# A style-modulated attention and a conditioned linear layer: which engine issues the load of x for the steps

## The chip, the core and the metric

The kernel runs on one core of a Trainium2 chip. The metric is the time of one execution on the device in microseconds. In float32 throughout; the products with 128x512 tiles are made from high and low parts in a rounded float32 form, three matmuls for each product.

## What is computed

```python
def modulated_linear(x, s, aff_w, aff_b, w, b):
    style = s @ aff_w.T + aff_b
    w_mod = w[None, :, :] * style[:, None, :]
    demod = jax.lax.rsqrt(jnp.sum(w_mod * w_mod, axis=2) + EPS)
    w_mod = w_mod * demod[:, :, None]
    return jnp.einsum('bni,boi->bno', x, w_mod) + b

def _L0_cond_ref(x, s, ...):                    # x: 64 x 128 x 512, s: 64 x 256
    kx = modulated_linear(x, s, k_aff_w, k_aff_b, k_w, k_b).reshape(B, N, H, D)   # 16 heads of 32
    q = k = v = kx
    scores = jnp.einsum('bnhd,bnjd->bnhj', q, k) / math.sqrt(D)
    A = jax.nn.softmax(scores, axis=-1)
    out = jnp.einsum('bnhj,bnjd->bnhd', A, v).reshape(B, N, F)
    return modulated_linear(out, s, o_aff_w, o_aff_b, o_w, o_b)

def _L1_cond_ref(x, mu, W_dec, b_dec, V):
    U = (mu @ W_dec + b_dec).reshape(B, IN_DIM + 1, K)                            # K = 30
    param = jnp.einsum('bik,kj->bij', U, V)
    return jnp.einsum('bsd,bde->bse', x, param[:, :-1, :]) + param[:, -1, :][:, None, :]

x = x + _L0_cond_ref(x, cond_512, ...)
x = x + _L1_cond_ref(x, cond_512, ...)
```

The attention is one over the 16 heads of each token, not over tokens.

## The kernel before

The 64 samples are worked through in 16 groups (`T`) of four samples (`Q`), 512 tokens each. A prologue on each engine loads and turns the two weight matrices, makes the per-sample factors, works out U for all samples and stores it to `u_scratch` in DRAM. Then `steps` (L220) writes out 17 steps. Step t does the scores and the softmax of group t, the K projection of group t + 1 and the output projection and second layer of group t - 1, and it turns x of group t + 2. So three groups are in flight.

The buffers that matter here:

- `xtok_v`, the x of one group as it lies in DRAM, 128 tokens by 4 samples by 512, 1 MB. It is the same memory as `pr`, in which the probabilities of the softmax stand. So the next x may land there only when VectorE has turned the probabilities into `turned` (L1085, semaphore `dve_turned`).
- `kn`, K by feature; `kq`, the same K with a head's 32 features on the partitions, for the scores; `kp`, K padded and arranged for the matmuls of the scores; `bds` (`k_diag`), four copies of `kp` on the diagonal of a block matrix.
- `aq`, `an`: the attention's result in the two layouts. `aq` is the same memory as `kn`.

DMAs change the layout between partitions. In each step there are sixteen moves of K from `kn` to `kq` of 64 KB, four placements of `kp` into `bds` of 256 KB, and sixteen moves of the result from `aq` to `an` of 64 KB. They are shared out between two issuing engines: SyncE (SP) issues nine moves of K (L297, `KS = 9`), two placements (L309) and eight moves of the result (L319); GpSimd (POOL) issues seven moves of K (L372), two placements (L379) and eight moves of the result (L389). Each engine issues in the order of its code, and an instruction that waits holds up all behind it.

In the order of SyncE's code a step is: the nine moves of K, when ScalarE has finished K of the next group (`act_k`, L798) and VectorE has read the old `kq` (`dve_kp`); the load of x of group t + 2 (L302), when `pr` is free (`dve_turned`) and the x before has been turned (`pe_t`); two placements, when VectorE has copied `kq` into `kp` (L1131, which waits for all sixteen moves); the moves of the result; the load of U for the second layer (L323); and the four stores of the output (L327). GpSimd's code has the moves of K, the placements and the moves of the result.

On TensorE a step is: the scores (L563), which wait for the placements of the step before (`k_placed`, `k_placed_pool`); the turning of V (L573); the K projection (L463); the output projection (L612); the probabilities times V (L635); the turning of three of the four tiles of the new x (L540, function `turn_x`, which waits for the load); U times x (L646); x turned back for the residual (L656); the second layer's product (L665); and the last tile of x (L540). In step 0 the parts that belong to an earlier group are missing.

The profile says Wp and Gp for the two halves of PSUM, and `arena` for all the buffers above, which are cut from one tensor.

Of the kernel before, what the change touches and what calls it, by code (L numbers as in the profile page):

```python
# [5 lines left out]
def cond_resid_kernel(  # L6
# [45 lines left out]
    Q = 4  # L52
    T = B // Q
# [15 lines left out]
    with ctx:  # L69
# [3 lines left out]
        def sem(name):  # L73
            return ctx.enter_context(nc.semaphore(name))
# [35 lines left out]
        xtok_v = xtok.rearrange("p (q f) -> p q f", q=Q)  # L110
# [84 lines left out]
        pe_u, act_u, pe_ut, dve_u, dve_pad = (  # L195
            sem(n) for n in ("pe_u", "act_u", "pe_ut", "dve_u", "dve_pad"))

        x_in = sem("x_in")
        u_in = sem("u_in")
        k0_moved, cleared_p = sem("k0_moved"), sem("cleared_p")  # L200
        k_moved, k_moved_pool = sem("k_moved"), sem("k_moved_pool")
# [37 lines left out]
        def chunk_before(n):  # L239

            return max((k for k in range(n) if place(k) == place(n)), default=None)
# [8 lines left out]
        def group(a, part, col):  # L250

            return a[D * part:D * (part + 1), TOK * col:TOK * (col + 1)]
# [3 lines left out]
        @block.sync  # L256
        def _(sp):

            sp.dma_start(cond_sb, cond[:, :]).then_inc(ld_cond, 16)
            for w, a in enumerate((k_aff_w, o_aff_w)):  # L260
                sp.dma_start(aff_in[:, w], a.rearrange("(t p) s -> p t s", p=P)).then_inc(ld_aff, 16)
            for w, a in enumerate((k_aff_b, o_aff_b)):
                sp.dma_start(aff_b[:, w, :], a.rearrange("(t p) -> p t", p=P),
                             allow_slow_non_contiguous=True).then_inc(ld_small, 16)
            for w, a in enumerate((k_w, o_w)):
                sp.dma_start(w_in[w], a.rearrange("(t p) i -> p t i", p=P)).then_inc(ld_w[w], 16)
            for w, a in enumerate((k_b, o_b)):
                sp.dma_start(bias[:, w, :], a.rearrange("(t p) -> p t", p=P),
                             allow_slow_non_contiguous=True).then_inc(ld_bias, 16)
            for n in range(2 * CH):  # L270
                pair, ch = n // CH, n % CH
                if chunk_before(n) is not None:
                    sp.wait_ge(pe_u, chunk_before(n) + 1)
                src = W_dec[:, 2 * pair * P * K:2 * (pair + 1) * P * K].rearrange("(m p) (h c) -> p m h c", p=P, h=2)
                for m in range(ST):
                    sp.dma_start(wc[place(n)][:, m], src[:, m, :, ch * CC:(ch + 1) * CC]).then_inc(ld_wc[place(n)], 16)
                if n == 3:
                    sp.dma_start(xtok_v, x[0:Q].rearrange("q n f -> n q f")).then_inc(x_in, 16)
                if n == 13:

                    sp.wait_ge(pe_t, 4)
                    sp.dma_start(xtok_v, x[Q:2 * Q].rearrange("q n f -> n q f")).then_inc(x_in, 16)

            for it in range(KT):
                sp.wait_ge(dve_u, 16 * (it // 2 + 1))
                sp.dma_start(u_dram[:, :, it, :, :].rearrange("t p q k -> p t q k"), us[it]).then_inc(st_u[it // 2], 16)
            for pair in range(2):
                sp.wait_ge(st_u[pair], 32)

            def body(t, r, nxt, cur, prev):  # L290
                if nxt:

                    sp.wait_ge(act_k, 4 * (t + 2))
                    sp.wait_ge(dve_kp, t + 1)
                    for n in range(KS):
                        k, q = n // Q, n % Q
                        sp.dma_start(group(kq, q, k), group(kn, k, q)).then_inc(k_moved, 16)  # L297
                if t < T - 2:

                    sp.wait_ge(dve_turned, 2 * (t + 1))  # L300
                    sp.wait_ge(pe_t, 4 * (t + 2))
                    sp.dma_start(xtok_v, x[Q * (t + 2):Q * (t + 3)].rearrange("q n f -> n q f")).then_inc(x_in, 16)  # L302
                if nxt:

                    sp.wait_ge(pe_s, 4 * (t + 1))
                    sp.wait_ge(dve_kp, t + 2)
                    for q in range(2):
                        p = slice(32 * q, 32 * (q + 1))
                        sp.dma_start(bds[p, q, :], kp[p, :, :, :].rearrange("p g c e -> p (g c e)"))\  # L309
                          .then_inc(k_placed, 16)  # L310
                if cur:

                    sp.wait_ge(act_aq, 4 * (t + 1))
                    if prev:
                        sp.wait_ge(act_ahi, 4 * t)
                        sp.wait_ge(dve_alo, 4 * t)
                    for n in range(AS):
                        k, q = n // Q, n % Q
                        sp.dma_start(group(an, k, q), group(aq, q, k)).then_inc(a_moved, 16)  # L319

                    if prev:
                        sp.wait_ge(pe_z, t)
                    sp.dma_start(ust[:, :, :, :], u_dram[t]).then_inc(u_in, 16)  # L323
                if prev:
                    for b in range(Q):
                        y_there(sp, t - 1, b)
                        sp.dma_start(out[Q * (t - 1) + b], yb_v[:, b, :]).then_inc(stored[b], 16)  # L327

            steps(sp, body)
            for b in range(Q):  # L330
                sp.wait_ge(stored[b], 16 * T)

        @block.gpsimd
        def _(pool):

            pool.memset(ident[:, :], 0.0).then_inc(cleared_ident, 1)
            pool.wait_ge(cleared_ident, 1)
            pool.affine_select(out=ident[:, :], in_=ident[:, :], compare_op=ALU.not_equal, fill=1.0, base=0,
                               pattern=[[-1, P]], channel_multiplier=1).then_inc(made_ident, 1)

            pool.memset(wlast[:, :, :], 0.0).then_inc(padded, 1)
            pool.memset(blast[:, :], 0.0).then_inc(padded, 1)
            pool.memset(v_rep, 0.0).then_inc(padded, 1)
            pool.wait_ge(padded, 3)
            pool.dma_start(wlast[:, :, 0:K], W_dec[:, F * K:(F + 1) * K].rearrange("(m p) k -> p m k", p=P))\
                .then_inc(ld_v, 16)
            pool.dma_start(bdec[:, :, :], b_dec[0:F * K].rearrange("(t p k) -> p t k", p=P, k=K)).then_inc(ld_v, 16)
            for q in range(Q):
                pool.dma_start(blast[KP * q:KP * q + K, :], b_dec[F * K:(F + 1) * K].rearrange("(k a) -> k a", a=1))\
                    .then_inc(ld_v, 16)  # L350
                pool.dma_start(v_rep[KP * q:KP * q + K, :], V[:, :]).then_inc(ld_v, 16)

            pool.memset(k_diag[:, 0:4096], 0.0).then_inc(zeroed, 1)
            pool.wait_ge(pe_w, 8)
            pool.memset(k_diag[:, 4096:8192], 0.0).then_inc(zeroed, 1)

            pool.wait_ge(act_k, 4)
            for k in range(4):
                for q in range(Q):
                    pool.dma_start(group(kq, q, k), group(kn, k, q)).then_inc(k0_moved, 16)  # L360

            pool.wait_ge(pe_u, 2 * CH)
            pool.memset(p_diag, 0.0).then_inc(cleared_p, 1)

            def body(t, r, nxt, cur, prev):
                if nxt:

                    pool.wait_ge(act_k, 4 * (t + 2))
                    pool.wait_ge(dve_kp, t + 1)
                    for n in range(KS, 16):  # L370
                        k, q = n // Q, n % Q
                        pool.dma_start(group(kq, q, k), group(kn, k, q)).then_inc(k_moved_pool, 16)  # L372
                if nxt:

                    pool.wait_ge(pe_s, 4 * (t + 1))
                    pool.wait_ge(dve_kp, t + 2)
                    for q in range(2, Q):
                        p = slice(32 * q, 32 * (q + 1))
                        pool.dma_start(bds[p, q, :], kp[p, :, :, :].rearrange("p g c e -> p (g c e)"))\  # L379
                            .then_inc(k_placed_pool, 16)  # L380
                if cur:

                    pool.wait_ge(act_aq, 4 * (t + 1))
                    if prev:
                        pool.wait_ge(act_ahi, 4 * t)
                        pool.wait_ge(dve_alo, 4 * t)
                    for n in range(AS, 16):
                        k, q = n // Q, n % Q
                        pool.dma_start(group(an, k, q), group(aq, q, k)).then_inc(a_moved_pool, 16)  # L389

            steps(pool, body)

        @block.tensor
        def _(pe):
# [132 lines left out]
            def body(t, r, nxt, cur, prev):  # L527
                def turn_x(n, tiles):

                    pe.wait_ge(x_in, 16 * (n + 1))  # L530
                    for i in tiles:
                        if n == 1:
                            pe.wait_ge(act_u, 2 * CH)
# [648 lines left out]
```

## Time and profile before

| | us |
|---|---|
| three runs | 723.73, 725.74, 732.39 |
| their median | 725.74 |
| the profiled execution | 728.91 |
| its span, first to last instruction | 727.1 |
| TensorE busy | 667.5 (92% of the span) |
| VectorE busy | 542.6 (75%) |
| ScalarE busy | 489.8 (67%) |
| GpSimd busy | 167.9 (23%) |

The mean granted clock of TensorE was 0.968 of full speed. Steps 0 to 15 begin some 37 us apart. PE is TensorE, PEld its weight loads, DVE VectorE, ACT ScalarE, POOL GpSimd, SP SyncE; SPq is SyncE's issuing. L372 is line 372 of the kernel before. Times in a timeline count from the start of the span. What stands in brackets at a row's end is the idle time of the engine before it, and what ended it. The numbers of lines above the change in the code are the same before and after; between the place on SyncE and the one on GpSimd they are five lower after, and from `turn_x` on three higher.

### The profile page before, as it was taken

The numbers are of one execution on the slowest core, as the hardware profiler recorded it, in microseconds if no ns is written. First come the engines' busy times: TensorE is split into PE (matmuls) and PEld (weight loads), VectorE is DVE, ScalarE is ACT, GpSimd is POOL, SyncE is SP. The second block draws the span as 40 slices with busy tenths as digits, with TensorE's granted clock in tenths as the row PEclk, the third lists the DMA queues.
The fourth block names the chain that finished last, engine by engine and source line by source line (L and its number), as shares of the span: only waits on it lengthen the run. The fifth ranks groups of instructions, "written<-read, shape, count | busy, mean of one in ns | idle before, by whom it ended". The sixth has DMA issues, their size and how long they took to land.

```text
span 727.1 us, 19048 instructions
## 1 busy us (share of the span) xinstructions
PE 667.5 (92%) x7582; PEld 557.7 (77%) x7582; DVE 542.6 (75%) x1246; ACT 489.8 (67%) x1154; POOL 167.9 (23%) x301
## 2 busy tenths in 40 slices
PE   5899767699999999999999999999999999998866
PEld 5577465588878888888888878888888888887655
DVE  1245377297979797979888888889797979796943
ACT  4455236486868686878687877787778778693540
POOL 5104030304040404040312231222222222222020
PEclk9789999799999999999999999999999999999889
DMA  8976950807182727363545445463627272816041
GB/s 227 351 217 184 337 155 5 233 20 229 70 228 79 214 92 201 107 186 121 176 130 164 143 143 165 124 183 109 198 81 225 67 240 59 248 52 187 11 132 58
DMA packets 73816, 111.77 MB, mean 154 GB/s; under 512 B 14196, under 2 KB 39876, under 8 KB 71808
## 3 DMA queue, kind: packets, MB, share of 16 engines
q1 hardware_dynamic: 64000, 86.02, 38.0%
q0 software_dynamic: 9728, 24.54, 12.9%
q8 instruction: 60, 0.98, 0.6%
q14 instruction: 28, 0.23, 0.1%
HBM read 40.26 MB, written 20.97 MB: 84 GB/s over the span
## 4 chain that ended last, share of the span: by engine, by line
PE 66%; DMA 12%; ACT 9%; SPq 9%; issue 2%; DVE 1%; DVEq 0%; POOL 0%; ACTq 0%; POOLq 0%
PE Wp L463 22%; PE Wp L612 16%; PE Gp L563 8%; SPq L297 5%; DMA arena<-in_x_dram 5%; PE Gp L635 5%; PE Wp L573 4%; ACT hi L768 3%; DMA u_scratch<-arena 3%; ACT arena L798 3%; PE Wp L540 3%; PE Wp L646 2%; DMA arena<-in_L_cond_W_dec_dram 2%; PE Wp L426 2%; PE Gp L656 2%
## 5 line engine op out<-in xcount | busy, mean ns | idle before, releaser
L372 POOL DMA_DIRECT2D arena<-arena x105 | 61.7, 596 | 323.0 <-ACT arena L798 322.8
L612 PE MATMUL Wp<-hi,w_hi 128*128 128x512 f32 x256 | 101.9, 398 | 12.1 <-DVE lo L1033 6.8
L1015 DVE SCALAR_TENSOR_TENSOR lo<-Wp,par,hi 128x128 fp32r<-128x128 f32 x240 | 65.8, 344 | 62.1 <-ACT hi L768 62.1
L612 PE MATMUL Wp<-lo,w_hi 128*128 128x512 f32 x256 | 101.4, 396 | 0.0
L798 ACT ACTIVATE arena<-Wp,bias,par 128x128 f32<-128x128 f32 x240 | 87.9, 454 | 19.6 <-PE Wp L463 19.6
L612 PE MATMUL Wp<-hi,w_lo 128*128 128x512 f32 x256 | 101.1, 395 | 0.0
L463 PE MATMUL Wp<-hi,w_hi 128*128 128x512 f32 x240 | 95.5, 398 | 3.7 <-ACT arena L792 3.7
L463 PE MATMUL Wp<-lo,w_hi 128*128 128x512 f32 x240 | 94.2, 393 | 0.0
L463 PE MATMUL Wp<-hi,w_lo 128*128 128x512 f32 x240 | 94.2, 392 | 0.0
L1033 DVE SCALAR_TENSOR_TENSOR lo<-arena,par,hi 128x128 fp32r<-128x128 f32 x256 | 71.5, 348 | 21.0 <-ACT hi L821 20.9
L862 ACT ACTIVATE arena<-Gp 128x512 f32<-128x512 f32 x64 | 37.9, 598 | 73.1 <-PE Gp L635 67.5
L821 ACT ACTIVATE hi<-arena,par 128x128 fp32r<-128x128 f32 x256 | 81.5, 401 | 5.4 <-DMA arena<-arena 3.5
L768 ACT ACTIVATE hi<-Wp,par 128x128 fp32r<-128x128 f32 x240 | 66.5, 386 | 18.6 <-PE Wp L540 18.3
L389 POOL DMA_DIRECT2D arena<-arena x128 | 62.7, 498 | 56.7 <-ACT arena L862 46.9
L1115 DVE SCALAR_TENSOR_TENSOR arena<-Wp,par,arena 128x128 f32<-128x128 f32 x256 | 69.0, 344 | 7.3 <-PE Wp L612 6.8
L851 ACT ACTIVATE arena<-arena 32x1024 f32<-32x1024 f32 x62 | 65.4, 1057 | 6.7 <-DVE arena L1085 5.6
L612 PEld LDWEIGHTS Wp<-hi,w_hi 128*128 128x128 f32 x256 | 49.1, 192 | 22.9 <-ACT hi L821 12.7
L635 PE MATMUL Gp<-arena 128*32 128x128 f32 x2048 | 60.9, 278 | 3.5 <-ACT arena L851 3.5
L563 PE MATMUL Gp<-arena,kp 128*32 128x128 f32 x2048 | 59.7, 273 | 4.5 <-ACT arena L887 3.8
L635 PEld LDWEIGHTS Gp<-arena 128*32 128x32 f32 x2048 | 56.6, 112 | 9.1 <-issue 9.1
L563 PEld LDWEIGHTS Gp<-arena,kp 128*32 128x32 f32 x2048 | 55.6, 110 | 8.2 <-issue 8.2
L612 PEld LDWEIGHTS Wp<-hi,w_lo 128*128 128x128 f32 x256 | 49.2, 192 | 10.4
(107 smaller groups left out, 1138.4 us busy)
## 6 DMA issues: line engine op xcount, KB each, us to landing
arena<-arena SPq DMA_DIRECT2D x263, 64.0 KB, 2.6
arena<-in_x_dram SPq DMA_DIRECT2D x16, 1024.0 KB, 5.7
out_dram<-arena SPq DMA_DIRECT2D x64, 256.0 KB, 4.3
arena<-arena POOLq DMA_DIRECT2D x249, 64.0 KB, 2.7
arena<-in_L_cond_W_dec_dram SPq DMA_DIRECT2D x64, 240.0 KB, 6.5
arena<-kp SPq DMA_DIRECT2D x30, 256.0 KB, 5.0
arena<-kp POOLq DMA_DIRECT2D x30, 256.0 KB, 5.5
u_scratch<-arena SPq DMA_DIRECT2D x4, 1024.0 KB, 9.3
```

The source lines that it names most:

```text
L389: pool.dma_start(group(an, k, q), group(aq, q, k)).then_inc(a_moved_pool, 16)
L463: last = pe.matmul(bank(m), a[w][:, i, m * P:(m + 1) * P], b[:, i, :], start=(i == 0 and n == 0), stop=(i == KT - 1 and n == 2))
L563: last = pe.matmul(g_bank(j)[32 * c:32 * (c + 1), (g % 4) * P:(g % 4 + 1) * P], kp[:, g, c, :], bd_scores[:, :, g, c, :], start=True, stop ...
L612: last = pe.matmul(w_bank(m), a[1][:, i, m * P:(m + 1) * P], b[:, i, :], start=(i == 0 and n == 0), stop=(i == KT - 1 and n == 2))
L635: last = pe.matmul(g_bank(j)[32 * q:32 * (q + 1), (g % 4) * P:(g % 4 + 1) * P], v_v[:, g, q, :], bd_probs[:, :, g, q, :], start=True, stop ...
L768: last = act.activation(hi[:, i, q * N:(q + 1) * N], w_bank(i)[:, q * N:(q + 1) * N], ACT.Copy, scale=factor(n, SK, i, q))
L798: last = act.activation(kn_v[:, m, q, :], w_bank(m)[:, q * N:(q + 1) * N], ACT.Identity, bias=bias[:, 0, m:m + 1], scale=factor(t + 1, DK, ...
L821: last = act.activation(hi[:, i, q * N:(q + 1) * N], an_v[:, i, q, :], ACT.Copy, scale=factor(t - 1, SO, i, q))
L851: last = act.activation(bdp[p, q, c], turned[p, c], ACT.Copy)
L1015: last = dve.scalar_tensor_tensor(out=lo[:, i, c], in0=w_bank(i)[:, c], scalar=factor(n, SK, i, q), in1=hi[:, i, c].bitcast(f32), op0=ALU. ...
L1033: last = dve.scalar_tensor_tensor(out=lo[:, i, c], in0=an_v[:, i, q, :], scalar=factor(t - 1, SO, i, q), in1=hi[:, i, c].bitcast(f32), op0 ...
L1115: last = dve.scalar_tensor_tensor(out=x1, in0=w_bank(m)[:, q * N:(q + 1) * N], scalar=factor(t - 1, DO, m, q), in1=x1, op0=ALU.mult, op1=A ...
```

## The change

The load of x of group t + 2 is taken out of SyncE's code and put into GpSimd's, behind GpSimd's seven moves of K and ahead of its placements, with the same two waits. Since another engine now issues it, it counts on a semaphore of its own, `x_in_pool`. The loads of the first two groups stay in SyncE's prologue and on `x_in`.

```diff
-        x_in = sem("x_in")
+        x_in, x_in_pool = sem("x_in"), sem("x_in_pool")
...
                         sp.dma_start(group(kq, q, k), group(kn, k, q)).then_inc(k_moved, 16)
-                if t < T - 2:
-
-                    sp.wait_ge(dve_turned, 2 * (t + 1))
-                    sp.wait_ge(pe_t, 4 * (t + 2))
-                    sp.dma_start(xtok_v, x[Q * (t + 2):Q * (t + 3)].rearrange("q n f -> n q f")).then_inc(x_in, 16)
                 if nxt:
...
                         pool.dma_start(group(kq, q, k), group(kn, k, q)).then_inc(k_moved_pool, 16)
+                if t < T - 2:
+
+                    pool.wait_ge(dve_turned, 2 * (t + 1))
+                    pool.wait_ge(pe_t, 4 * (t + 2))
+                    pool.dma_start(xtok_v, x[Q * (t + 2):Q * (t + 3)].rearrange("q n f -> n q f")).then_inc(x_in_pool, 16)
                 if nxt:
...
                 def turn_x(n, tiles):
 
-                    pe.wait_ge(x_in, 16 * (n + 1))
+                    if n < 2:
+                        pe.wait_ge(x_in, 16 * (n + 1))
+                    else:
+                        pe.wait_ge(x_in_pool, 16 * (n - 1))
```

SyncE in one step of the kernel before, from the last stores of a step on. In these rows `in_x_dram` is x, 32x512 a move of K (L297) or of the result (L319), and 32x2048 a placement:

```order
L327 DMA out_dram<-arena 128x512 [waits dve_y] x3
L297 DMA arena<-arena 32x512 [waits dve_kp,act_k]
L297 DMA arena<-arena 32x512 x8
L302 DMA arena<-in_x_dram 128x4x512 [waits pe_t,dve_turned]
L309 DMA arena<-kp 32x2048 [waits dve_kp,pe_s]
```

The same place after the change:

```order
L322 DMA out_dram<-arena 128x512 [waits dve_y] x3
L297 DMA arena<-arena 32x512 [waits dve_kp,act_k]
L297 DMA arena<-arena 32x512 x8
L304 DMA arena<-kp 32x2048 [waits dve_kp,pe_s]
L304 DMA arena<-kp 32x2048
```

The load is gone from between the moves and the placements; nothing else on SyncE has moved.

GpSimd in one step of the kernel before (L372 the moves of K, L379 the placements, L389 the moves of the result):

```order
L372 DMA arena<-arena 32x512 [waits dve_kp,act_k]
L372 DMA arena<-arena 32x512 x6
L379 DMA arena<-kp 32x2048 [waits dve_kp,pe_s]
L379 DMA arena<-kp 32x2048
L389 DMA arena<-arena 32x512 [waits dve_alo,act_ahi,act_aq]
```

And after it (L367 are now the moves of K, and L372 is the load of x):

```order
L367 DMA arena<-arena 32x512 [waits dve_kp,act_k]
L367 DMA arena<-arena 32x512 x6
L372 DMA arena<-in_x_dram 128x4x512 [waits pe_t,dve_turned]
L379 DMA arena<-kp 32x2048 [waits dve_kp,pe_s]
L379 DMA arena<-kp 32x2048
L389 DMA arena<-arena 32x512 [waits dve_alo,act_ahi,act_aq]
```

The load stands behind seven moves where it stood behind nine, and ahead of GpSimd's placements where it stood ahead of SyncE's.

## Rows read from the trace of the kernel before

**Rows 1.** waits of TensorE (line waited for: total us, times, longest us)

```profile
PE Wp L540 <- DMA arena<-in_x_dram: 9.8, 6, 6.2
...
PE Gp L563 <- ACT arena L887: 3.8, 14, 0.8
```

**Rows 2.** timeline of TensorE in two steps (start us, us, line, [idle before])

```profile
245.13 3.70 PE L635 MATMUL Gp<-arena 128*32 128x128 f32 x128
...
248.76 1.53 PE L540 MATMUL Wp<-ident,arena 128*128 128x128 f32 x12
...
282.24 3.70 PE L635 MATMUL Gp<-arena 128*32 128x128 f32 x128
...
286.25 1.53 PE L540 MATMUL Wp<-ident,arena 128*128 128x128 f32 x12 [0.30 <-DMA arena<-in_x_dram]
...
292.40 3.70 PE L563 MATMUL Gp<-arena,kp 128*32 128x128 f32 x128 [0.23 <-ACT arena L887]
```

**Rows 3.** windows, step to step (window, us, busy times, granted clock, DMA share, GB/s)

```profile
237.08:274.19 37.11, 36.89 (x445) 31.30 (x444) 31.78 (x75) 28.98 (x69) 9.05 (x17) 1.00 0.49 150
...
423.17:461.40 38.23, 36.92 (x445) 31.30 (x444) 31.81 (x75) 28.98 (x69) 9.05 (x17) 1.00 0.49 146
...
sum 486.86, PE 480.21 PEld 407.03 DVE 413.19 ACT 376.69 POOL 117.88; mean PE 36.94 PEld 31.31 DVE 31.78 ACT 28.98 POOL 9.07
```

**Rows 4.** timeline of SyncE, three steps

```profile
237.08 5.59 SPq L297 DMA_DIRECT2D arena<-arena  x9
...
274.19 6.11 SPq L297 DMA_DIRECT2D arena<-arena  x9
...
280.42 0.51 SPq L302 DMA_DIRECT2D arena<-in_x_dram  x1
...
423.17 6.73 SPq L297 DMA_DIRECT2D arena<-arena  x9
```

**Rows 5.** timeline of GpSimd, two steps

```profile
237.34 4.16 POOL L372 DMA_DIRECT2D arena<-arena  x7 [21.39 <-ACT arena L798]
...
274.45 4.15 POOL L372 DMA_DIRECT2D arena<-arena  x7 [20.76 <-ACT arena L798]
...
284.11 0.98 POOL L379 DMA_DIRECT2D arena<-kp  x2 [5.51 <-DVE kp L1131]
```

**Rows 6.** timeline of VectorE in the second of these steps

```profile
273.02 2.36 DVE L1085 STREAM_TRANSPOSE arena<-arena 128x1024 f32<-128x1024 f32 x2
...
276.42 2.78 DVE L1109 COPY arena<-arena 32x1024 f32<-32x1024 f32 x4
...
282.34 1.22 DVE L1131 COPY kp<-arena 128x2048 f32<-128x2048 f32 x1
```

**Rows 7.** DMA issues of the whole program (count, KB each, median us to landing)

```profile
arena<-arena SPq DMA_DIRECT2D x263, 64.0 KB, 2.6
...
arena<-in_x_dram SPq DMA_DIRECT2D x16, 1024.0 KB, 5.7
...
arena<-arena POOLq DMA_DIRECT2D x249, 64.0 KB, 2.7
...
arena<-in_L_cond_o_w_dram SPq DMA_DIRECT2D x1, 1024.0 KB, 13.3
...
kp<-in_L_cond_V_dram POOLq DMA_DIRECT2D x4, 60.0 KB, 6.9
```

**Rows 8.** GpSimd's moves of K in 274 to 282 us (duration ns min/median/max)

```profile
L372 POOL DMA_DIRECT2D arena<-arena x7: 496/498/788, 274.5 to 277.9; - x7
```

**Rows 9.** landing of GpSimd's two placements of kp, issued at 284 us

```profile
DMA to landing us min/median/max: 5.4/6.3/7.2
```

**Rows 10.** step 0: two windows as in rows 3, and the scores L563

```profile
132.20:138.40 6.20, 0.01 (x3) 0.00 (x0) 1.23 (x1) 2.06 (x4) 3.37 (x7) 0.70 0.88 258
138.40:142.60 4.20, 3.43 (x16) 3.20 (x17) 1.76 (x7) 2.93 (x12) 1.53 (x4) 0.63 1.00 258
...
142.62 3.70 PE L563 MATMUL Gp<-arena,kp 128*32 128x128 f32 x128 [0.74 <-DMA arena<-kp]
```

## The prediction

> **What bounds the kernel now.** I read the waits of TensorE first. It is waited for far more than it waits: inside the steps its one wait of weight is L540, the transposes of the next x, for the load of x [rows 1]. That row holds 9.8 us in 6 waits, the longest 6.2 us; the longest is step 0's, so the other five share 3.6 us. L563, the scores of the next step, waits 3.8 us in 14 pieces for ScalarE, which this change does not touch.
>
> Then TensorE's timeline around L540 in two steps [rows 2]. In one, the probabilities times V (L635) start at 245.13 and run 3.70 us; L540 follows without a pause at 248.76. In the next, L635 ends at 282.24 + 3.70 = 285.94, and L540 starts at 286.25 with 0.30 us of idle time put down to x. So x is late in some steps and just in time in the others.
>
> The windows from one step's first move of K to the next one's say what this costs [rows 3]: a step without the wait takes 37.11 us, the one with the longest wait 38.23. The thirteen such steps sum to 486.86 us, and 13 x 37.11 = 482.43, so 4.4 us stand above the undisturbed period; the five waits are the 3.6 of them that bear x's name. A chain of waits that names x in many steps says only that x came last, not by how much: what can be won is the distance to the next thing in line, TensorE's own work.
>
> **Why x is late.** On SyncE the load stands behind nine moves of K. They take 5.59 us from 237.08, 6.11 from 274.19 and 6.73 from 423.17 [rows 4]; the load follows each time within 0.12 us (280.42 in the middle one), so near 242.8, 280.4 and 430.0. GpSimd's seven moves begin 0.26 us after SyncE's and take 4.15 or 4.16 us [rows 5]: they end at 241.50 and 278.60, and by the same offset near 427.6. Behind them x can be issued 1.3, 1.8 and 2.4 us sooner. The gain in issue is greatest in the steps that wait, because there it was SyncE's issuing that stretched.
>
> **The changes, part by part.**
>
> SyncE loses one load in each of 14 steps, with its two waits. Nothing on SyncE comes sooner by it: the next rows there wait for VectorE's copy into kp, which starts at 282.34, after the load had been issued at 280.42 [rows 4, 6]. Worth 0.
>
> GpSimd gains the same load and waits. The wait for the turned probabilities is met: the two transposes start at 273.02 and take 2.36 us, so they end at 275.38, 3.2 us before 278.60 [rows 5, 6]. The wait for the transposes of the x before is a step old. What is queued behind on GpSimd is the placement of kp, issued at 284.11, 5.5 us later [rows 5]; even an issue of 1 us does not push it. Worth 0, and if that cover were gone, the next step's scores would start later by what is missing.
>
> How long x takes from GpSimd's issue to landing is the one price that this trace does not show. The limit: issued at 241.50 it is needed at 248.76, issued at 278.60 at 285.94, so 7.3 us are free [rows 2, 5]. From below: a 64 KB move lands after 2.6 us from SyncE and 2.7 from GpSimd, and x takes 5.7 on SyncE, 3.1 more than the move; 2.7 + 3.1 = 5.8 us [rows 7]. From above: GpSimd's loads of V, 60 KB, took 6.9 us; with the same 3.1 that makes 10.0 us [rows 7]. That row is far off, though: it is from the start of the program, where a 1 MB load on SyncE took 13.3 us, 2.3 times what x takes in the steps, and 6.9 / 2.3 = 3.0 lies beside the 2.7 of the moves. I take 6.2 us: the lower bound and an estimated 0.4 for the longer list of pieces and for VectorE's copies, next. Then x lands 1.1 us before TensorE wants it, and all waits of the steady steps go.
>
> GpSimd's issuing is slowed while VectorE copies. Its moves take 496 ns at least and up to 788 in one step [rows 8], seven of them 4.15 us and not 3.5, and VectorE's four copies run from 276.42 for 2.78 us, over the last three moves and 0.6 us of the place where x is now issued [rows 5, 6]. The Trainium skill has this as a rule (DMA: Bandwidth & Descriptors, section SWDGE vs HWDGE vs iDMA): GpSimd writes its descriptors into SBUF, VectorE locks it out there in its two-port mode, and what SyncE issues is immune. It speaks against this change. By the row the overlap costs 0.6 x (788 - 496) / 788 = 0.2 us; as a full lock it would cost 0.6, and x would still land in time, so the sum is the same by both.
>
> The last K moves on SyncE now share the DMA engines with x, where they ran ahead of it. VectorE's copy into kp waits for them and runs right behind its twelve sums (282.34, [rows 6]); a delay of d moves it, and with it the placements, by up to d. The last placement lands at about 284.6 + 7.2 = 291.8 us, and the scores start at 292.40 [rows 5, 8, 9]. That is 0.6 us of slack, less the 0.3 that TensorE now comes sooner. But those 7.2 us were beside x, which now lands about 1.4 us sooner (it ended L540's wait at 286.25; 278.60 + 6.2 = 284.8), and I expect the placements to get about that back. For d I take 0.5 us (bounds 0 and 2), costing nothing.
>
> Step 0 stands apart. TensorE sat idle 6.2 us for x, ran sixteen transposes in 3.43 us, with a granted clock of 0.63 over 138.40 to 142.60 (a mix of the two levels, 1.2 and 2.4 GHz), and then waited 0.74 us more for the placement of kp [rows 1, 10]. The 6.2 us are thus covered by kp but for what the placement gains from an earlier x: up to 1.4 us less d. Against it stands the clock. In 132.20 to 138.40 TensorE was all but idle and the granted clock was 0.70 on the mean [rows 10]; its scores at 142.62 then ran as fast as in a steady step. With x earlier, the transposes end earlier and a second idle stretch of some 3 us precedes these scores; if they fell to the lower level, then by the transposes (0.214 us each here, 12 in 1.53 us or 0.128 each in a steady step, [rows 2, 10]) their 3.6 us would grow by up to 0.68 x 3.6 = 2.4. From -1.4 to +2.4: I take 0.
>
> **The sum.** Between 3.6 us (the waits) and 4.4 (the periods) I take 3.9, nothing for step 0, nothing for the rest. The profiled execution took 728.91 us, so 725.0. The median of the three runs, 725.74, is 3.2 us below that execution; the same 3.9 off the median gives 721.8.
>
> **Rivals.**
>
> (A) The forecast: x hidden in all steady steps, 721.8, with a range of its own from 720 to 724.
>
> (B) The wait moves on. Either the K moves on SyncE are held up by x by more than the slack, and the scores wait for kp instead of L540 for x; or the gains of issue are eaten by the longer landing where SyncE hiccups; or step 0 takes its +2.4 and the rest is half won. For it: the slack of 0.6 us in the step shown. Against: the placements slowed only where x ran beside them. Each of these gives back 2 to 4 us: about 725.
>
> (C) The other side: x from GpSimd takes longer than 7.3 us. The place is L540 in every one of 13 steps, the price is (landing time - 7.3) each; from 7.6 us on it eats the whole gain, at 8.3 it gives 13 x 1.0 - 3.9 = +9.1, so 735, and from 8.7 on it is more than 2% slower. For it: the V loads. Against: the moves, which land as fast from either queue. The Trainium skill (DMA: Bandwidth & Descriptors, section Bandwidth) gives 6.15 us as the busy span alone of a 1 MB load issued by GpSimd; with its 1 us to the first byte that would be an estimated 7.2 us, just at the limit. No row of this trace shows such a load.
>
> (D) More than forecast: step 0 gives its 1.4 us, and some of the 3.8 us before L563 goes too: about 719.
>
> That the change does nothing at all, because GpSimd's wait would hold x until SyncE's old time, is excluded by the 3.2 us above.
>
> **Chances.** A 0.60, B 0.20, C 0.16, D 0.04. The predicted time is A's. The range runs from 718.5 to 729: below it D's end, above it the larger part of C. Two per cent is 14.5 us and about what a measurement of this kernel can tell from no change. Only C from 8.7 us on gets there: slower 0.05, faster 0.01, within 2% 0.94.
>
> **What would show it.** In the profile after: the load of x on GpSimd, issued some 4.2 us after its first move and landing about 6.2 us later; no wait of L540 for x but step 0's; periods of 37.1 us throughout; the scores L563 still waiting for ScalarE and not for kp; SyncE's last move of K landing at most 0.5 us later than now. A landing above 7.3 us, a period above 37.3 in most steps, or a new wait for kp at L563 would prove me wrong.

## The result: slower, and the profile after

| | before | after |
|---|---|---|
| median of six runs, us | 730.38 | 754.56 |
| range, us | 723.73 to 736.66 | 751.35 to 758.24 |
| profiled execution (span), us | 728.91 (727.1) | 758.24 (756.4) |

The ratio is 1.036 (95% interval 1.032 to 1.041). It and the ratios below are taken from the fast executions alone (none over 1.5% above the fastest of its kernel), and are not the quotients of the medians shown. The forecast was 721.8 us, with a range of 718.5 to 729.0.

In the rows of the kernel after, L367 are GpSimd's moves of K, L372 is its load of x, and L304 are SyncE's placements; on TensorE L543 turns x, L638 is the probabilities times V and L566 the scores; L1134 is VectorE's copy into kp and L865 ScalarE's copy of the attention's result; L649 is U times x and L1118 the residual sum ahead of it. They answer to L372, L302, L309, L540, L635, L563, L1131, L862, L646 and L1115 of before.

The waits (engine, line, what it waited for: us in total, times, longest):

```profile
ACT arena L865 <- DMA arena<-arena: 73.6, 12, 10.4
DVE kp L1134 <- DMA arena<-arena: 45.2, 12, 12.7
...
PE Gp L566 <- DMA arena<-kp: 27.6, 13, 5.2
...
PE Wp L543 <- DMA arena<-in_x_dram: 9.3, 5, 5.4
...
PE Wp L649 <- DVE arena L1118: 3.6, 4, 1.2
```

The wait for x is about what it was before: 9.3 us, of which 5.4 are step 0's, against 9.8 and 6.2 [rows 1]. So the steady steps still wait 3.9 us for x, where they waited 3.6. What is new is that VectorE's copy into kp waits for moves of K, and TensorE's scores wait for the placements of kp.

The windows from one step's first move of K to the next one's show that the loss is in the period of the steps:

```profile
162.94:200.06 37.12, 36.89 (x445) 31.29 (x444) 31.77 (x75) 28.98 (x69) 10.25 (x18) 1.00 0.51 150
...
278.30:317.77 39.47, 36.86 (x445) 31.28 (x444) 32.22 (x75) 28.53 (x69) 9.96 (x18) 1.00 0.49 142
317.77:358.84 41.07, 38.17 (x445) 32.59 (x444) 32.22 (x75) 28.53 (x69) 9.98 (x18) 0.96 0.47 136
...
sum 515.74, PE 486.22 PEld 412.70 DVE 416.69 ACT 371.76 POOL 129.03; mean PE 37.40 PEld 31.75 DVE 32.05 ACT 28.60 POOL 9.93
```

The thirteen periods sum to 515.74 us where they were 486.86 [rows 3]: 28.9 us more, and the spans are 29.3 us apart. (Step 0 lost 6.4 us besides, and an earlier end of the prologue gave 5.4 back; both are told below.) One step, the first row, is as fast as an undisturbed one of before, and I come back to it.

How a step loses its time is in the chain of waits of the step from 278.30 (start, us, what):

```profile
283.38 5.68 DMA arena<-arena
289.06 0.02 issue
289.08 1.24 DVE kp L1134
...
291.37 6.90 DMA arena<-kp
298.27 0.25 issue
298.51 1.50 PE Gp L566 x46
```

and in the timelines of the two issuing engines, SyncE's

```profile
278.30 6.63 SPq L297 DMA_DIRECT2D arena<-arena  x9
290.39 1.90 SPq L304 DMA_DIRECT2D arena<-kp  x2
```

and GpSimd's:

```profile
278.56 4.16 POOL L367 DMA_DIRECT2D arena<-arena  x7 [22.51 <-ACT arena L801]
282.71 0.91 POOL L372 DMA_DIRECT2D arena<-in_x_dram  x1
```

GpSimd issues x at 282.71, 4.41 us into the step. SyncE issues its ninth move at 283.38, 0.67 us after it, and that move lands 5.68 us later, at 289.06. The last move of before landed 2.0 us after its issue in most steps. VectorE's copy into kp starts at 289.08, 10.8 us into the step instead of 8.15, the placements follow it, and the scores wait for them. TensorE's timeline in this step and a later one:

```profile
286.35 3.70 PE L638 MATMUL Gp<-arena 128*32 128x128 f32 x128
289.98 1.53 PE L543 MATMUL Wp<-ident,arena 128*128 128x128 f32 x12
...
298.51 3.70 PE L566 MATMUL Gp<-arena,kp 128*32 128x128 f32 x128 [2.61 <-DMA arena<-kp]
...
338.27 5.01 PE L566 MATMUL Gp<-arena,kp 128*32 128x128 f32 x128 [2.90 <-DMA arena<-kp]
```

Here L543 follows L638 without a pause, as forecast. The 2.61 us before the scores are what the change brought, against 0.23 in [rows 2]. In the later step the scores themselves take 5.01 us and not 3.70. The window over them says why; its granted clock is 0.59, a mix of the two levels, 1.2 and 2.4 GHz, right after the idle time:

```profile
338.20:341.60 3.40, 3.33 (x76) 3.36 (x80) 0.96 (x4) 0.71 (x2) 0.00 (x0) 0.59 0.73 207
```

Before, no window of the steady steps was below 1.00. All the scores together, L566, are busy for 68.1 us after and L563 for 59.7 before.

Did the ninth move's data run late, or only its report? The DMA queues between 285.1 and 287.4 us answer that (queue: packets, MB, share of 16 engines). q0 is GpSimd's, q1 SyncE's:

```profile
DMA packets 206, 0.83 MB, mean 359 GB/s; under 512 B 3, under 2 KB 3, under 8 KB 206
q0 software_dynamic: 201, 0.82, 92.5%
q1 hardware_dynamic: 5, 0.01, 0.9%
```

While x moves, SyncE's queue moves next to nothing, though its move was issued at 283.38. In the next 1.6 us it has 48 packets. The data itself stood behind x.

### The profile page after: what moved, and what is told of

It reads as the page before. It is cut to its first block, busy times and chain, and to the rows that moved or that the text cites. A ratio compares the mean times of both kernels' runs of the same rounds, so it can differ in the third digit from the quotient of the medians.

```text
span 756.4 us, 19048 instructions
## 1 busy us (share of the span) xinstructions
PE 672.9 (89%) x7582; PEld 564.9 (75%) x7582; DVE 546.5 (72%) x1246; ACT 484.2 (64%) x1154; POOL 179.9 (24%) x315
## 4 chain that ended last, share of the span: by engine, by line
PE 44%; DMA 27%; SPq 11%; ACT 9%; DVE 4%; issue 3%; POOL 2%; DVEq 0%; POOLq 0%; ACTq 0%
PE Wp L463 19%; DMA arena<-kp 11%; DMA arena<-arena 10%; PE Gp L566 9%; SPq L297 8%; ACT arena L801 5%; PE Wp L615 5%; PE Wp L576 4%; DMA u_scratch<-arena 3%; ACT hi L824 3%; DMA arena<-in_L_cond_W_dec_dram 2%; DVE kp L1134 2%; PE Wp L426 2%; SPq L276 2%; PE Gp L463 1%
## 5 line engine op out<-in xcount | busy, mean ns | idle before, releaser
L367 POOL DMA_DIRECT2D arena<-arena x105 | 61.2, 591 | 342.6 <-ACT arena L801 339.3
L566 PE MATMUL Gp<-arena,kp 128*32 128x128 f32 x2048 | 68.1, 296 | 29.0 <-DMA arena<-kp 27.6
L865 ACT ACTIVATE arena<-Gp 128x512 f32<-128x512 f32 x64 | 34.3, 603 | 90.0 <-DMA arena<-arena 73.6
L566 PEld LDWEIGHTS Gp<-arena,kp 128*32 128x32 f32 x2048 | 64.0, 120 | 32.8 <-issue 32.8
L1118 DVE SCALAR_TENSOR_TENSOR arena<-Wp,par,arena 128x128 f32<-128x128 f32 x256 | 69.0, 343 | 6.9 <-PE Wp L615 6.4
L389 POOL DMA_DIRECT2D arena<-arena x128 | 62.7, 498 | 36.7 <-ACT arena L865 33.6
L795 ACT ACTIVATE arena<-Wp 128x512 f32<-128x512 f32 x64 | 33.1, 604 | 51.9 <-PE Wp L576 48.1
L638 PE MATMUL Gp<-arena 128*32 128x128 f32 x2048 | 60.9, 278 | 3.5 <-ACT arena L854 3.5
L638 PEld LDWEIGHTS Gp<-arena 128*32 128x32 f32 x2048 | 56.6, 112 | 9.2 <-issue 9.2
```

Of the source, the lines that this page charges most:

```text
L566: last = pe.matmul(g_bank(j)[32 * c:32 * (c + 1), (g % 4) * P:(g % 4 + 1) * P], kp[:, g, c, :], bd_scores[:, :, g, c, :], start=True, stop ...
L638: last = pe.matmul(g_bank(j)[32 * q:32 * (q + 1), (g % 4) * P:(g % 4 + 1) * P], v_v[:, g, q, :], bd_probs[:, :, g, q, :], start=True, stop ...
L1118: last = dve.scalar_tensor_tensor(out=x1, in0=w_bank(m)[:, q * N:(q + 1) * N], scalar=factor(t - 1, DO, m, q), in1=x1, op0=ALU.mult, op1=A ...
```

## The experiments

Two theories at the start. Theory 1: what is issued behind the 1 MB load, on whatever queue, gets through the shared DMA engines only when the load is nearly done. Theory 2: it is something of GpSimd's queue, its place ahead of SyncE's or a fixed price of its issue. Times into a step are counted from its first move of K. "Before" is the kernel before, run beside each.

**Eight moves each, x still on GpSimd.** Now all sixteen moves should be out ahead of x.

```diff
-    KS = 9
+    KS = 8
```

> The changed kernel with the moves of K shared out eight and eight, so that SyncE issues its last move at 4.5 us and GpSimd the load of x at 4.9 to 5.0 us, after all sixteen. Theory 1: no move of K is behind x; the last lands by 7.5 us, the copy into kp starts at 8.15, x lands near 11.5 us, before TensorE wants it, and the period is 37.1 to 37.4 us: 721 to 727 us. Theory 2 (GpSimd's queue is served ahead of SyncE's or slows it, whatever the order of issue): the last moves of SyncE still land after 9 us and the period stays over 39 us, time over 745.

Measured: 735.78 us against 729.06, ratio 1.011 (1.004 to 1.018), so some 70% of the loss is gone, but it is not the 721 to 727 us expected. The thirteen periods sum to 488.50 us, near before's 486.86. Two steps side by side, first SyncE's timeline, then GpSimd's, then VectorE's copy:

```profile
242.20 4.95 SPq L297 DMA_DIRECT2D arena<-arena  x8
...
279.31 6.17 SPq L297 DMA_DIRECT2D arena<-arena  x8
```

```profile
247.31 0.79 POOL L372 DMA_DIRECT2D arena<-in_x_dram  x1
...
284.41 0.79 POOL L372 DMA_DIRECT2D arena<-in_x_dram  x1
```

```profile
250.36 1.22 DVE L1134 COPY kp<-arena 128x2048 f32<-128x2048 f32 x1
...
290.81 1.23 DVE L1134 COPY kp<-arena 128x2048 f32<-128x2048 f32 x1 [3.27 <-DMA arena<-arena]
```

In the first step SyncE issues its last move at 246.56, 0.75 us before x, and the copy starts 8.16 us into the step, without a wait. In the second SyncE's issuing stretched to 6.17 us; its last move goes out 0.46 us behind x, and the copy starts 11.5 us into the step. The code and the queues are the same; SyncE's issuing stretched, and with that the order of the two issues changed. The stretching alone does not do it: in the kernel before SyncE's moves took 6.11 us in the step from 274.19, and the copy started at 8.15 us [rows 4, 6]. That speaks for theory 1, and it explains the one fast step of the changed kernel: there GpSimd issued x at 5.10 us, 0.11 us behind SyncE's ninth move, and the move landed at 7.2. What is left of the loss is mostly step 0, which takes 40.0 us and not 36.1 by its period.

**All on SyncE, x ahead of the ninth move.**

```diff
                     for n in range(KS):
+                        if n == KS - 1 and t < T - 2:
+                            sp.wait_ge(dve_turned, 2 * (t + 1))
+                            sp.wait_ge(pe_t, 4 * (t + 2))
+                            sp.dma_start(xtok_v, ...).then_inc(x_in, 16)
                         k, q = n // Q, n % Q
...
-                    sp.dma_start(xtok_v, ...).then_inc(x_in, 16)
```

> The kernel before, all on SyncE, but with the load of x issued between the eighth and the ninth move of K. Theory 1: the ninth move is behind x here too, and lands near 10.5 us and not at 7.0; the copy into kp starts there, the scores wait 2 to 3 us for kp in every step, period 39 to 40 us, time 745 to 760. Theory 2 (it is GpSimd's queue that does it): the ninth move lands by 8.5 us, the period is at most 37.5, time 722 to 732.

Measured: 762.88 us against 729.06, ratio 1.048 (1.041 to 1.056). SyncE's timeline, and the landing of the move behind x, in one step:

```profile
244.59 0.53 SPq L299 DMA_DIRECT2D arena<-in_x_dram  x1
245.17 0.53 SPq L301 DMA_DIRECT2D arena<-arena  x1
```

```profile
DMA to landing us min/median/max: 5.0/5.0/5.0
```

That is 3 us above the range expected. It is the same loss with a load that GpSimd does not issue. One position in one queue costs more than 30 us.

**A third queue: ScalarE issues x.** In the run before, x and the move behind it are in one queue; this one puts x into a queue of its own.

```diff
-                    sp.dma_start(xtok_v, ...).then_inc(x_in, 16)
...
+                            if h == 1 and q == Q - 1 and t < T - 2:
+                                act.wait_ge(pe_t, 4 * (t + 2))
+                                act.dma_start(xtok_v, ...).then_inc(x_in, 16)
                             last = act.activation(bdp[p, q, c], turned[p, c], ACT.Copy)
```

> The kernel before with the load of x issued by ScalarE, a third queue, ahead of its last copy of the turned probabilities, near 4.4 us of a step. Theory 1: the order of issue counts and not the queue or the engine, so SyncE's and GpSimd's last moves, issued after 4.5 us, land near 10 us; copy into kp at 10 or later, period over 39 us, time over 750. Theory 2 (GpSimd's queue in particular holds SyncE up): the moves land by 8 us, the period is at most 37.7 us, with 0.5 us for ScalarE's issue, time 722 to 735.

Measured: 762.15 us against 729.15, ratio 1.049 (1.040 to 1.058), with four runs from 760.41 to 769.26. The place was not the expected one. ScalarE's load went out 1.2 us into the step and not at 4.4, beside the first of the four copies that its code has (ScalarE's timeline):

```profile
236.30 1.06 ACT L849 ACTIVATE arena<-arena 32x1024 f32<-32x1024 f32 x1
236.37 0.38 ACTq L848 DMA_DIRECT2D arena<-in_x_dram  x1
```

So eleven of the sixteen moves, on both other queues, are issued behind it. SyncE's moves from the third on landed 5.8 to 7.3 us after their issue:

```profile
DMA to landing us min/median/max: 5.8/6.6/7.3
```

and the copy into kp waited for them (3.12 us in this step). The queues between 237.7 and 240.9 us show that next to nothing else moved while x did (q10 is ScalarE's):

```profile
DMA packets 316, 0.65 MB, mean 202 GB/s; under 512 B 1, under 2 KB 1, under 8 KB 316
...
q10 hardware_dynamic: 315, 0.65, 79.9%
q1 hardware_dynamic: 1, 0.00, 0.0%
```

Theory 2 is out: GpSimd's queue had nothing to do with the load here, and GpSimd's own moves were held up like SyncE's, by up to 6.9 us from issue to landing in this step.

**A quarter of the load.** The changed kernel, with only 256 KB of x loaded in the steps. It leaves out three of the four samples of each group of x.

```diff
-                    pool.dma_start(xtok_v, x[Q * (t + 2):Q * (t + 3)].rearrange(...))
+                    pool.dma_start(xtok_v[:, 0:1], x[Q * (t + 2):Q * (t + 2) + 1].rearrange(...))
```

> The changed kernel, but GpSimd's load brings only the first of the four samples of x, 256 KB and not 1 MB; the other three are not loaded in the steps. Theory 1 (the ninth move waits for the bytes of x ahead of it in the shared DMA engines): x lands 3 us sooner, near 7.8 us, and the ninth move, 10.8 us in the changed kernel, lands by 8.2 us; the copy into kp starts at 8.15 to 8.4, the period is 37.1 to 37.3, time 720 to 727. Theory 2 (a fixed price of an issue from GpSimd between the moves, such as its descriptors): the ninth move still lands after 9.5 us, the period stays over 38.5.

Measured: 722.87 us against 729.15, ratio 0.993 (0.988 to 0.997). The load lands after 3.6 us and not 6.8, and the move behind it in the step from 231.47 after 3.2 us. VectorE's copy in that step has no wait:

```profile
239.68 1.23 DVE L1134 COPY kp<-arena 128x2048 f32<-128x2048 f32 x1
```

It starts 8.21 us into the step. The loss goes with the size of the load ahead of the move (bytes and pieces both fell to a quarter), not with an issue from GpSimd. In all but one of the steps the ninth move landed 8.2 to 9.0 us into the step, up to 0.8 later than expected, and the placements had the slack for it. The periods sum to 482.83 us, which is 13 x 37.14: next to no wait in the steady steps. That is also the most that could be won from them.

**Ten moves on SyncE, three of them held up by x.**

```diff
-    KS = 9
+    KS = 10
```

> The changed kernel with ten moves of K on SyncE and six on GpSimd: GpSimd issues x about 0.6 us sooner, near 3.8 us, and three of SyncE's moves are issued behind it, not one or two. If the moves behind x land with x's own landing, however many they are, the last lands near 10.2 to 10.8 us as in the changed kernel, and the period is 39 to 40 us (750 to 760 us). If each move behind x pays for itself, the last lands after 12 us in the steps that had 10.8, and the period is over 41 us.

Measured: 761.07 us against 727.19, ratio 1.050 (1.042 to 1.057). In the step from 321.02 SyncE's ten moves, GpSimd's load and VectorE's copy are:

```profile
321.02 6.24 SPq L297 DMA_DIRECT2D arena<-arena  x10
```

```profile
324.71 0.92 POOL L372 DMA_DIRECT2D arena<-in_x_dram  x1
```

```profile
332.01 1.23 DVE L1134 COPY kp<-arena 128x2048 f32<-128x2048 f32 x1 [2.66 <-DMA arena<-arena]
```

Four moves are issued behind x. The first, at 324.76 and only 0.05 us behind it, lands after 2.1 us; the other three land after 5.3 to 5.8 us. The copy starts at 11.0 us with three moves held up, against 10.8 with one. Most steps have 10.8 to 12.0, and the median over the steady steps is 11.2, against 10.8 in the steps of the changed kernel that have a move held up. So two more moves cost a few tenths of a microsecond together, and the load itself costs the rest. The moves behind x land with x, a little later the more there are; the time is 1 us above the range that I had given.

**x only when SyncE's moves have landed.**

```diff
+                    pool.wait_ge(k_moved, 16 * KS * (t + 1))
                     pool.wait_ge(dve_turned, 2 * (t + 1))
```

> The changed kernel, but GpSimd also waits until SyncE's nine moves of K have landed before it issues the load of x. Theory 1 (SyncE's ninth move is issued after the load of x and gets through the shared DMA engines only when x is nearly done): the ninth move lands 7.0 to 7.6 us after a step's first move again, the copy into kp starts at 8.15 us, no wait of the scores for kp; but x is issued near 7.1 us and lands near 13.7, 2 us after TensorE wants it (11.7), so the wait is L540's in every steady step and the period is 39.0 to 39.5 us. Theory 2 (a load in GpSimd's queue slows everything around it, whoever is ahead): the placements, which now run beside x, land late too, the scores wait for kp as well, and the period is over 40 us.

Measured: 812.42 us against 729.06, ratio 1.110 (1.097 to 1.123). The first half of theory 1's expectation held (the copy into kp starts at 8.15 to 8.5 us), the second did not: the period was 44.0 us and not 39. DMA issues of this kernel:

```profile
arena<-in_x_dram POOLq DMA_DIRECT2D x14, 1024.0 KB, 9.0
...
arena<-kp SPq DMA_DIRECT2D x30, 256.0 KB, 8.4
```

Issued at 7.3 us or later, x runs beside the placements and both land later: x took 9.0 us and not 5.7, a placement 8.4 and not 5.0. So the wait fell on L543, 74.9 us in all. Of what theory 2 expected here, the late placements and a period over 40 us came, but the scores did not wait for kp in any steady step. This run by itself does not decide between the two. Too late is dearer than too early in this kernel.

**Seven moves on SyncE, nine and x on GpSimd.** This issues x at 5.59 us into a step, when SyncE did before (5.7), but from GpSimd, with SyncE's last move 1.9 us ahead of it.

```diff
-    KS = 9
+    KS = 7
```

> The changed kernel with seven moves of K on SyncE and nine on GpSimd: SyncE issues its last at 3.8 us, and GpSimd issues x at 5.7 us, the time at which SyncE issued it in the kernel before. This prices the queue by itself. Theory 1: no move is behind x, the copy into kp starts at 8.15; x lands 6.5 us after its issue and not 5.5, near 12.2, so L540 waits 0.5 us in each steady step, period 37.6 to 37.7, 2 to 3 us slower than before. A theory in which GpSimd's queue costs more than this would show the period over 38.5.

> The kernel with seven moves on SyncE and nine and x on GpSimd once more, with more rounds, to settle whether it beats the kernel before. From its first run: x lands near 11.3 us, the waits of L540 are left only where GpSimd's issuing stretched, ratio to before between 0.990 and 1.000.

Measured: 727.44 us against 729.15 the first time (0.996, 0.991 to 1.001), 726.32 against 727.19 the second (0.998, 0.995 to 1.002). No difference that can be measured, and not the 2 to 3 us slower that I expected. Of its DMA issues:

```profile
arena<-in_x_dram POOLq DMA_DIRECT2D x14, 1024.0 KB, 5.8
```

Issued at the same time as in the kernel before, x from GpSimd lands about as soon as from SyncE, 5.8 us against 5.7 [rows 7]. Issued at 5.1 us it does not. The two kernels with eight moves each, the one above and the one below, both issue x then; over the steady steps it lands, first from GpSimd, then from SyncE, after

```profile
DMA to landing us min/median/max: 5.9/6.4/7.2
...
DMA to landing us min/median/max: 5.3/5.5/7.3
```

So GpSimd's queue cost from next to nothing to some 0.9 us. How much of the 6.8 us of the changed kernel is the queue, and how much a load issued sooner, beside moves still under way, these runs do not separate.

**Two tries at a faster kernel.** Eight moves on each with x left on SyncE:

```diff
-    KS = 9
+    KS = 8
```

> The kernel before with the moves of K shared out eight and eight: SyncE issues x at 5.1 us and not at 5.7. By both theories x lands near 10.8 us, the waits of L540 in the steady steps (3.6 us in the profile before) go, the copy into kp stays at 8.15 us, period 37.1 to 37.2 us: 3 to 4 us faster than before.

Measured: 730.17 us against 729.06, ratio 1.000 (0.995 to 1.004), and not 3 to 4 us faster. Eight of the thirteen steps did become 37.1 us. In two others GpSimd's last moves came out behind x, one move in the first and four in the second, and those steps took 40.1 and 43.0. GpSimd's timeline in the second of them:

```profile
384.15 0.98 POOL L372 DMA_DIRECT2D arena<-arena  x2 [20.73 <-ACT arena L798]
387.88 3.13 POOL L372 DMA_DIRECT2D arena<-arena  x6 [2.75 <-issue]
```

x was issued by SyncE at 388.93, before the last four of these, which landed 5.8 to 6.0 us after their issue. So it is symmetric: here GpSimd's moves were the ones behind SyncE's load.

And x in two loads, the columns for the first three tiles ahead:

```diff
-                    sp.dma_start(xtok_v, ...).then_inc(x_in, 16)
+                    sp.dma_start(xtok_v[:, :, 0:3 * P], ...).then_inc(x_in, 16)
+                    sp.dma_start(xtok_v[:, :, 3 * P:], ...).then_inc(x_last, 16)
...
+                        if n >= 2 and i == 3:
+                            pe.wait_ge(x_last, 16 * (n - 1))
```

> The kernel before with SyncE's load of x cut in two: first the 384 columns that the three transposes right behind the probabilities times V need, then the 128 columns of the last tile, each with a semaphore of its own. The first part lands 0.5 to 0.7 us before the whole did, so the waits of L540 in the steady steps (3.6 us in the profile before) shrink to 1 us or less; no move of K is behind x. Period 37.2 us and 2 to 3 us faster than before; if the short pieces of 512 bytes cost more than that, no difference.

Measured: 728.21 us against 729.15, ratio 1.000 (0.996 to 1.004). The waits for x in the steady steps went from 3.6 us to under 0.5, as expected, but the scores waited for kp in a few steps, and the time was the same. No version ran that beats the kernel before by more than its measurement is uncertain, except the one that loads a quarter.

## Why the prediction was wrong

Right: GpSimd issues x 4.41 us after SyncE's first move (4.15 after its own); its waits hold nothing up; the wait of L540 is hidden in most steps; SyncE loses nothing by the load that it gives up. The step from 162.94, in which no move was behind x, and the quarter load show the 37.1 us period that I forecast. The other step without a move behind x, from 399.06, took 39.09 us: GpSimd's issuing had stretched, x went out at 6.57 us, and L543 waited 1.8 us for it.

The step that failed is the price of the last K moves on SyncE: "For d I take 0.5 us (bounds 0 and 2), costing nothing." In twelve of the fourteen steps the move landed 10.6 to 12.7 us into the step, where the kernel before has 7.0 to 8.5: step against step, d is 2.2 to 4.9 us, above the upper bound in every one. I had thought of two queues that share the DMA engines piece by piece. The rows said nothing on a small move issued behind a large load, since in the kernel before the load was always issued behind the moves of its step; I should have bounded d by the landing of x itself, 5.7 us [rows 7]. With that bound, the copy into kp is up to 3 or 4 us late against a slack that I had worked out at 0.6 us, and the periods come out 2 us or more longer. The place of the damage was thus named (rival B: "the K moves on SyncE are held up by x by more than the slack, and the scores wait for kp"), and its size was not: B had 725 us and a chance of 0.20.

Of the 28.9 us in the thirteen periods, TensorE's timeline gives 18.9 to longer waits before the scores (each less the 0.23 us of before). Another 5.8 are the scores themselves, which ran at the lower clock after some of these waits: 8.4 us of extra busy time less the 2.6 of step 0. Of the 4.2 us that are left, 2.5 are L649's: the last quarter of the residual sum stands behind the copy into kp in VectorE's order and came up to 1.0 us late. (The row of L649 has 3.6 us; 1.2 of them are a wait after the steady steps, which the kernel before has too.) The remaining 1.7 us are small pieces: 0.9 a pause within the scores of one step, 0.2 the waits for x. ScalarE's copy of the result also waits for the moves of K, 73.6 us in all, but TensorE was never idle for it. Step 0 took 42.5 us and not 36.1, which I had bounded by +2.4: it had a wait of 5.17 us before the scores and scores at the lower clock, 6.32 us and not 3.70. In return the prologue ended 5.4 us sooner in this execution, at 120.40 and not 125.78. The change does not touch the prologue, and over the runs of the experiments step 0 begins anywhere between 118.7 and 127.9 us.

A second term was off, and it ate the gain. I had put the landing of x at 6.2 us and all waits for it in the steady steps at nothing. The median was 6.8 us, and in three of the steady steps x landed 7.9 to 8.1 us after its issue, over the 7.3 us free. With the stretched step from 399.06 that makes 3.9 us of waits for x, where there were 3.6. So the damage stands against no gain at all. One reading of the rows was also too simple: x was late before not only where SyncE's issuing stretched. In the steps from 199.33, 498.51 and 610.71, which all had a wait of L540, SyncE issued x at 5.7 to 5.9 us, as in the undisturbed steps or 0.2 later, and x landed only 6.5 to 6.7 us after that. An earlier issue does not cure that.

Rival C, a landing over 7.3 us in every step, was the other side that I gave weight. It came in those three steps only, and there it cost 2.1 us in all. The bound of 10.0 us from the loads of V was far off: the slowest landing in the steady steps was 8.1 us. The estimated 7.2 us of that rival lies above the medians measured, 6.8 us here and 5.8 in the first run with seven moves.

The Trainium skill (DMA: Bandwidth & Descriptors, section Queues, rings and completion order) says that a DMA engine takes its queues in turn and changes only at a packet's end, where a packet typically holds some 9 to 17 descriptors and never more than 64. These runs show no such turns within x. If the engines share x alike, each has 32 of its 512 pieces of 2 KB, so with packets of the typical size it would have come to SyncE's move about midway; yet SyncE's queue had 5 packets beside 201 of x, and 1 beside 315 when ScalarE issued x. At 64 descriptors the share would fit into one packet, but the profile counts x in packets of 4 KB from GpSimd (0.82 MB in 201) and of 2 KB from ScalarE (0.65 MB in 315). So it is shown that the move waits until the load is nearly done. Why the engines stay with the load, no run here shows.

The rule of the Trainium skill that I did weigh (the same page, section SWDGE vs HWDGE vs iDMA), VectorE's copies slowing GpSimd's issue, agrees in its direction with the rows after: the load's issue takes 0.91 us at 282.71, beside such a copy, and 0.79 in the kernel with eight moves each, behind them. That difference is 0.1 us, next to nothing, as I had put it down.

## What to carry to other kernels

When a large load is moved ahead in time, list every small transfer that will now be issued behind it, on all queues, and price each at the landing of the load, not at its own. Put loads that have slack behind the last small transfer that something waits for, with a margin for the stretches of issuing: 0.75 us was too little here, 1.9 us was enough in both runs. And a load that the chain of waits names in many steps (it has 5.1% of the span before) may be worth only the 0.5% by which it is later than the next thing.

## What the hardware did that I had not expected

SyncE's last move of K, 64 KB, lands 2.0 us after its issue in most steps of the kernel before. When 1 MB had been issued ahead of it, in most steps by 0.6 us, it landed 5.6 to 7.7 us after its issue with the load on GpSimd's queue and 5.0 to 7.1 on SyncE's own (steady steps). With the load from ScalarE 4 us ahead it was 5.4 to 7.0 us.

The instants of issue do not give the order to the last tenth. Ahead of GpSimd's load by 0.11 us, a move landed after 2.2 us (step from 162.94); 0.05 us behind it, in the run with ten moves, one still landed after 2.1. Ahead of ScalarE's load by 0.04 us, a move of SyncE landed after 7.3 us (at 236.33).

A load in ScalarE's code behind three copies was issued while the first of them ran. Its place behind them in that engine's code did not hold it back.

The moves of K and of the result took as long to land from GpSimd as from SyncE, 2.7 and 2.6 us [rows 7]. The 1 MB load took 5.8 us from GpSimd and 5.7 from SyncE when issued 5.6 to 5.7 us into a step, and 6.4 and 5.5 us when issued at 5.1.
